# Second layer's weights applied inside the last gather, and the last pass's end reordered

## The diff under test

In the third layer the rows that go to the table are now `relu(layernorm(x))` itself, written by ScalarE with no matmul (`row2`). The multiplication by `wl2` is applied to a tile's weighted sum when the tile is finished in the last gather (`summed`: two transposes, a copy, four matmuls in `ps_m`), and `moments` reads `ps_m`; it is called four rounds later than before. In the end of the last pass the second half of the group of tiles 20 to 22 is put together with the second half of the last group (`end`), the count blocks of both are loaded to other buffers (`end_block` lies over the gather's buffers), and tile 24's product comes after the first half of the group of tiles 20 to 22.

```diff
@@ -335,6 +335,9 @@
         last_block = [wreg[:, KH * HID + b * HW // 2:KH * HID + (b + 1) * HW // 2].bitcast(BF16) for b in range(NB)]
+        end_block = [G[:, :, :].rearrange("p b f -> p (b f)").bitcast(BF16)[:, b * HW:(b + 1) * HW] for b in range(4)]
+        SUMS5 = (len(GROUPS) - 2) * T
+        assert GROUPS[-2] == range(T - 5, T - 2) and GROUPS[-1] == range(T - 2, T)
         assert UPPER + RING * 3 * D // 2 <= 9600 and KH * HID + NB * HW // 2 <= 3 * KH * HID
@@ -649,15 +652,38 @@
             uses = [len(range(b, len(PASS) * BLOCKS, NB)) + LATER[b] for b in range(NB)]
-            for j, group in enumerate(GROUPS):
+            def block_to(to, s, q, hb):
+                a, z = HALVES[hb]
+                t = tile_at(q)
+                sp.dma_start(to[:, 0:(z - a) * P], adj_ranked[hb][t * P:(t + 1) * P, :]).then_inc(s, 16)
+            for j, group in enumerate(GROUPS[:-2]):
                 for hb, (a, z) in enumerate(HALVES):
                     for b, q in enumerate(group):
-                        t = tile_at(q)
                         w(sp, L["ro"]["sums"], j * T + a)
                         sp.wait_ge(ranked[b], 16 * uses[b])
-                        sp.dma_start(last_block[b][:, 0:(z - a) * P], adj_ranked[hb][t * P:(t + 1) * P, :])\
-                            .then_inc(ranked[b], 16)
+                        block_to(last_block[b], ranked[b], q, hb)
                         uses[b] += 1
+            sp.wait_ge(L["ro"]["sums"], SUMS5)
+            for b in range(4):
+                sp.wait_ge(ranked[b], 16 * uses[b])
+                block_to(last_block[b], ranked[b], T - 5 + b, 0)
+                uses[b] += 1
+            sp.wait_ge(acc_done, 3 * PER_PASS)
+            sp.wait_ge(kept, 32)
+            block_to(end_block[3], kept, T - 1, 0)
+            for b in range(3):
+                sp.wait_ge(ranked[b], 16 * uses[b])
+                block_to(end_block[b], ranked[b], T - 5 + b, 1)
+            sp.wait_ge(L["ro"]["sums"], SUMS5 + HALF_T)
+            sp.wait_ge(ranked[3], 16 * uses[3])
+            block_to(last_block[0], ranked[3], T - 2, 1)
+            sp.wait_ge(kept, 48)
+            block_to(last_block[1], kept, T - 1, 1)
@@ -1131,23 +1157,18 @@
-            def evacuated2(t):
-                act.wait_ge(S["mm"], t + 1)
+            def row2(t):
                 act.wait_ge(ln_ready, 2 + TI + t)
-                act.activation(H[:, t, 0:D], product_bank(t)[:, 0:D], ACT.Identity, scale=rstd[:, t:t + 1])\
-                    .then_inc(S["out"], 1)
+                act.activation(H[:, t, 0:D], x[:, t, :], ACT.Relu, bias=nmr[:, t:t + 1], scale=rstd[:, t:t + 1]).then_inc(S["out"], 1)
             for t in range(T):
                 act.wait_ge(ln_var, 2 + TI + t)
                 act.activation(std[:, t:t + 1], std[:, t:t + 1], ACT.Sqrt).then_inc(ln_std, 1)
-                w(act, S["mm"], t - 1)
-                act.wait_ge(S["turned"], t + 1)
-                act.activation(tile_T[:, t % 2, 0:D], turning_bank(t)[:, 0:D], ACT.Copy).then_inc(S["lhs"], 1)
                 if t not in (0, HALF_T):
-                    evacuated2(t - 1)
+                    row2(t - 1)
                 if t in (HALF_T - 1, T - 1):
-                    evacuated2(t)
+                    row2(t)
@@ -1164,10 +1185,20 @@
-            for q in range(T):
+            def root6(q):
                 t = tile_at(q)
                 act.wait_ge(ln_var, 2 + TI + T + q)
                 act.activation(std[:, t:t + 1], std[:, t:t + 1], ACT.Sqrt).then_inc(ln_std, 1)
+            def summed_turned(q):
+                act.wait_ge(L["t2"]["turned"], q + 1)
+                act.activation(tile_T[:, q % 2, D:2 * D], ps_m[:, 0:D], ACT.Copy).then_inc(L["t2"]["lhs"], 1)
+            def rows6(q):
+                t = tile_at(q)
                 act.wait_ge(ln_ready, 2 + TI + T + q)
@@ -1180,6 +1211,13 @@
                 act.activation(last_part(q, 0), ps_m[:, D:2 * D], ACT.Copy).then_inc(S["part1"], 1)
+            summed_turned(0)
+            for q in range(T):
+                root6(q)
+                rows6(q)
+                if q + 1 < T:
+                    summed_turned(q + 1)
             second6(T - 1)
@@ -1462,10 +1471,6 @@
                             mm.then_inc(ds["used"], 1)
-                        if after and hb:
-                            after(s)
-                if after:
-                    after(None)
                 pe.wait_ge(ds["out"], (d + 1) * T)
@@ -1480,23 +1485,7 @@
-            def turn2(t, bank, free):
-                S = L["t2"]
-                pe.wait_ge(S["centred"], t + 1)
-                w(pe, S["lhs"], free)
-                for k in range(KD):
-                    mm = pe.transpose(bank[:, k * P:(k + 1) * P], tile_in[:, t % 2, k * P:(k + 1) * P], ident[:, :])
-                return mm
-            def multiply2(t, bank, free):
-                S = L["t2"]
-                pe.wait_ge(S["lhs"], t + 1)
-                w(pe, S["out"], free)
-                for k in range(KD):
-                    mm = pe.matmul(bank[:, 0:D], tile_T[:, t % 2, k * P:(k + 1) * P], wl2[:, k, :], start=k == 0, stop=k == KD - 1)
-                return mm
-            dense(4, after_dense(L["t2"], PASS[4], turn2, multiply2))
-            pe.wait_ge(L["t2"]["out"], T)
+            dense(4)
@@ -1539,7 +1528,23 @@
-            for q in range(T):
+            def summed(q):
+                t, S2 = tile_at(q), L["t2"]
+                pe.wait_ge(acc_done, first_round(5) + ready_at(q))
+                w(pe, S["part1"], q)
+                for k in range(KD):
+                    mm = pe.transpose(ps_m[:, k * P:(k + 1) * P], acc256[:, t, k * P:(k + 1) * P], ident[:, :])
+                mm.then_inc(S2["turned"], 1)
+                pe.wait_ge(S2["lhs"], q + 1)
+                for k in range(KD):
+                    mm = pe.matmul(ps_m[:, 0:D], tile_T[:, q % 2, D + k * P:D + (k + 1) * P], wl2[:, k, :],
+                                   start=k == 0, stop=k == KD - 1)
+                mm.then_inc(S2["mm"], 1)
+            def multiplied(q):
                 t = tile_at(q)
@@ -1550,13 +1555,41 @@
                 mm.then_inc(S["mm"], 1)
+            summed(0)
+            for q in range(T):
+                multiplied(q)
+                if q + 1 < T - 1:
+                    summed(q + 1)
                 for j, g in enumerate(GROUPS[:-1]):
                     if q == g[-1] + 1:
                         group(j, 0)
-                    if q == min(g[-1] + 3, T - 1):
+                    if q == g[-1] + 3 and j < len(GROUPS) - 2:
                         group(j, 1)
-            group(len(GROUPS) - 1, 0)
-            group(len(GROUPS) - 1, 1)
+                if q == T - 2:
+                    summed(T - 1)
+            def end(hb, made, sources):
+                a, z = HALVES[hb]
+                for t in range(a, z):
+                    if (t - a) % 2 == 0:
+                        pe.wait_ge(S["made"], made + min(t - a + 2, HALF_T))
+                    for b, (q, block) in enumerate(sources):
+                        for m in range(3):
+                            mm = pe.matmul(dense_out(t), block[:, (t - a) * P:(t - a + 1) * P], last_part(q, m),
+                                           start=b == 0 and m == 0 and (t - a) % 2 == 0, stop=b == len(sources) - 1 and m == 2,
+                                           skip_group_check=True)
+                    mm.then_inc(S["sums"], 1)
+            pe.wait_ge(S["part3"], T)
+            pe.wait_ge(ranked[3], 16 * (uses[3] + 1))
+            pe.wait_ge(kept, 48)
+            end(0, SUMS5, [(T - 2, last_block[3]), (T - 1, end_block[3])])
+            for b in range(3):
+                pe.wait_ge(ranked[b], 16 * (uses[b] + 1))
+            pe.wait_ge(ranked[3], 16 * (uses[3] + 2))
+            pe.wait_ge(kept, 64)
+            end(1, SUMS5 + HALF_T, [(T - 5 + b, end_block[b]) for b in range(3)] + [(T - 2, last_block[0]), (T - 1, last_block[1])])
@@ -2143,18 +2176,16 @@
                 ve.wait_ge(ln_std, 2 + TI + t)
-                ve.reciprocal(rstd[:, t:t + 1], std[:, t:t + 1]).then_inc(ln_ready, 1)
+                ch.link(ve.reciprocal(rstd[:, t:t + 1], std[:, t:t + 1]))
+                ve.scalar_tensor_tensor(out=nmr[:, t:t + 1], in0=mv[:, t, 0:1], scalar=-1.0, in1=rstd[:, t:t + 1],
+                                        op0=ALU.mult, op1=ALU.mult).then_inc(ln_ready, 1)
             def tile2(t):
-                S = L["t2"]
                 ve.wait_ge(ds["out"], PASS[4] * T + t + 1)
                 ch.link(ve.bn_stats(stats[:, t, :], x[:, t, :]))
                 ch.link(ve.bn_aggr(mv[:, t, :], stats[:, t, :]))
                 ve.tensor_scalar(std[:, t:t + 1], mv[:, t, 1:2], EPS, None, ALU.add).then_inc(ln_var, 1)
-                w(ve, S["turned"], t - 1)
-                ve.tensor_scalar(tile_in[:, t % 2, 0:D], x[:, t, :], mv[:, t, 0:1], 0.0, ALU.subtract, ALU.max)\
-                    .then_inc(S["centred"], 1)
```

(41 more changed lines are left out.)

## The computation

```python
# third: a weighted sum over 100000 edges
h = jnp.maximum(_layernorm(x, axis=-1), 0.0)
xw = h @ L2_gnn_weight
msgs = edge_weight[:, None] * xw[src]
x = x + relu(segment_sum(msgs, dst))
# fourth: degree-normalised sum of nodes and edge features
h = jnp.maximum(_layernorm(x, axis=-1), 0.0)
agg_h = segment_sum((h * norm_out[:, None])[src], dst)
agg_e = segment_sum(edge_attr_64, dst)
x = x + relu(concatenate([agg_h, agg_e]) @ L3_gnn_weight * norm_in[:, None] + bias)
```

## The kernel as it stood

| what | value |
|---|---|
| device time, median of 3 runs | 2727.65 us (2726.73 to 2732.61) |
| the profiled execution's own time | 2731.91 us |
| its span | 2729.9 us |
| TensorE (PE) busy | 2012.1 us (74%) |
| VectorE (DVE) busy | 1607.7 us (59%) |
| GpSimd (POOL) busy | 1508.4 us (55%) |
| ScalarE (ACT) busy | 549.2 us (20%) |
| mean DMA rate | 166 GB/s |

### One profiled run, no edit

How to read it: one execution, slowest core, us unless ns; L and a number is a source line. 1 busy time by engine, 2 the same in 40 slices (tenths; PEclk the granted TensorE clock), 3 DMA queues, 4 the chain that set the end, 5 groups by cost and what they waited for, 6 DMA issues and landing times.

```text
span 2729.9 us, 32404 instructions
## 1 busy us (share of the span) xinstructions
PE 2012.1 (74%) x10914; PEld 1294.1 (47%) x10968; DVE 1607.7 (59%) x2953; ACT 549.2 (20%) x1121; POOL 1508.4 (55%) x1487
## 2 busy tenths in 40 slices
PE   4999355546743988997999999888999315654565
PEld 3555243434313877543444444336887214543454
DVE  8793666653356878025687888754023555565663
ACT  1344133322124433321111111020012000100100
POOL 0145777777774432237677777700012777777753
PEclk9999555558876999998999999999999557877777
DMA  4335566674436987137777887813333334444452
GB/s 135 123 141 177 169 168 162 166 185 150 144 108 201 320 289 270 58 122 226 232 248 248 246 255 249 238 48 132 100 103 98 102 105 151 147 129 151 128 124 88
DMA packets 244436, 452.89 MB, mean 166 GB/s; under 512 B 117900, under 2 KB 148116, under 8 KB 237489
## 3 DMA queue, kind: packets, MB, share of 16 engines
q0 software_dynamic: 88016, 283.11, 34.8%
q1 hardware_dynamic: 62494, 109.50, 11.9%
q10 hardware_dynamic: 93764, 58.28, 7.1%
HBM read 357.41 MB, written 93.43 MB: 165 GB/s over the span
## 4 chain that ended last, share of the span: by engine, by line
PE 18%; POOL 12%; DMA 10%; DVE 8%; issue 7%; DVEq 1%; ACT 0%; SPq 0%; POOLq 0%; ACTq 0%
POOL G L799 12%; DMA G<-table_hp,idx 5%; PE ps_o L1458 5%; PE ps_o L1410 4%; DMA G<-table,idx 4%; DVE acc L1800 3%; PE ps_T L1458 2%; DVE acc L1794 2%; PE ps_o L1366 2%; DVE H L2217 1%; PE ps_T L1537 1%; PE ps_o L1537 1%; PE ps_T L1393 1%; DMA wreg<-adj_ranked 1%; DVE acc L1835 1%
## 5 line engine op out<-in xcount | busy, mean ns | idle before, releaser
L799 POOL DMA_INDIRECT G<-table,idx x832 | 844.9, 1015 | 259.0 <-issue 208.7
L1800 DVE TENSOR_TENSOR acc<-acc,G 128x256 f32 (+1 forms) x832 | 465.4, 559 | 345.6 <-DMA G<-table,idx 172.9
L799 POOL DMA_INDIRECT G<-table_hp,idx x416 | 430.0, 1034 | 141.7 <-issue 87.4
L1410 PE MATMUL ps_o<-x,wreg 128*128 128x512 bf16 x1832 | 408.1, 381 | 9.9 <-DVE x L2075 4.0
L1794 DVE SCALAR_TENSOR_TENSOR acc<-G,wt,acc 128x256 f32 x416 | 201.6, 485 | 215.0 <-DMA G<-table,idx 148.5
L1410 PEld LDWEIGHTS ps_o<-x,wreg 128*128 128x128 bf16 x1875 | 184.1, 98 | 239.0 <-issue 20.1
L1458 PE MATMUL ps_o<-acc,G 128*128 128x256 bf16 x1700 | 264.4, 273 | 0.0
L731 POOL DMA_INDIRECT table<-H,node_of x25 | 24.0, 962 | 315.0 <-ACT H L1138 314.7
L1547 PE MATMUL ps_m<-ident,H 128*128 128x128 f32 x50 | 14.0, 373 | 225.2 <-ACT H L1172 225.2
L1273 PE MATMUL ps_o<-wreg 128*128 128x100 bf16 x588 | 117.7, 370 | 82.5 <-DVE wreg L1911 82.5
L1220 PE MATMUL ps_o<-wreg,tile_T 128*128 128x512 f32 x400 | 177.9, 595 | 0.0
(11 more groups left out here) (303 smaller groups left out, 2964.4 us busy)
## 6 DMA issues: line engine op xcount, KB each, us to landing
table<-G ACTq DMA_DIRECT2D x25, 1024.0 KB, 4.0
wreg<-adj_ranked SPq DMA_DIRECT2D x63, 384.0 KB, 4.6
G<-table,idx POOLq DMA_INDIRECT x832, 2.8
adj<-wreg ACTq DMA_DIRECT2D x13, 800.0 KB, 5.4
adj_ranked<-G SPq DMA_DIRECT2D x25, 416.0 KB, 6.9
G<-adj_ranked SPq DMA_DIRECT2D x25, 416.0 KB, 3.2
wreg<-adj_ranked SPq DMA_DIRECT2D x25, 416.0 KB, 5.3
adj<-acc ACTq DMA_DIRECT2D x12, 800.0 KB, 5.9
```

The source lines that it names most:

```text
L799: po.indirect_dma_start(out=gathered(width, h, u), out_offset=None, in_=table, in_offset=bass.IndirectOffsetOnAxis(ap=idx[:, kind, r:r + 1 ...
L1410: mm = pe.matmul(sum_bank(j, t)[:, :], piece_of(m, n, z - a)[:, b, (t - a) * P:(t - a + 1) * P], set_part(SETS[j][n - 1 - b], k), start=b ...
L1800: return ve.tensor_tensor(view[:, t, :], view[:, t, :], row, ALU.max if kind == "max" else ALU.add)
```

## On the chip

New time over old: 0.9913, so faster.

The change took the kernel from 2728.18 us (median of 4 runs, the three of the table before and one more, 2726.73 to 2732.61) to 2705.18 us (4 runs, 2703.34 to 2706.77), a ratio of 0.9913 with a 95% interval of 0.9901 to 0.9925. The profiled execution took 2705.32 us, its span is 2703.4 us.

What follows compares the result with a forecast made beforehand. TensorE was to bound the dense pass's second half, GpSimd's issue the gather, and block loads to stand on the end's path. 16 - 7 + 12 = 21 us off 2727.65 gave about 2706 us; no range, slower case about 2740 us.

Steps and rivals of the forecast that it cites:

- The dense pass, 16 us forecast: Dense pass feeding the third layer: 14 us leave TensorE's path, 2 us more behind it; gather starts about 16 us earlier.
- 13 insertions: Dense pass, second half: 0.22 us of transposes and 0.86 us of matmuls per tile leave TensorE's path, 14 us in all.
- the gain behind the pass would be small: Behind the dense pass: 12 more tiles lose their matmuls, but VectorE and scatters nearly keep that pace; only 2 us counted.
- The gather, 7 us longer forecast: Last gather: GpSimd's issue is the limit, but part of VectorE's stalls for TensorE comes through, adding 7 us.
- The step that failed: Gather: VectorE stalls some 4 us behind a group's matmuls; GpSimd runs only eight rounds ahead, so part comes through.
- the strongest way that was named to a slower kernel: Gather: VectorE stalls at most tiles, some 1.5 us each reaching GpSimd; 40 us against 28 gained, about 2740 us.
- The end, 12 us forecast: After the gather: block loads and scatter queueing leave, the last tile's chain is more exposed; net 12 us gained.
- three loads of count blocks off the path: End: block loads of 4.30, 4.00 and 4.30 us, about 5.2 us each with issue, leave the path, nearly 16 us.
- output scatters that no longer queue up: End: the output scatters no longer queue up, which gives 4 us.
- the last tile's chain: End: the last tile's chain behind the first group's half lies some 8 us more exposed.

## Review

### Why the prediction held, and where its parts did not

The main cause of the measured gain is the dense pass that feeds the third layer, shortened by 16.2 us (243.1 to 226.9 us from its first matmul to the first gather). With the weights moved and the end left in its old order the same stretch took 226.8 us; with the end reordered alone it stayed at 243.5 us. So the weights do it, not the end.

The total was forecast at 2706 us (21 us off 2727.65, which is 2706.65) and came out at 2705.2 us, but only one of the three terms was sized right. The other two were off by 9 and 6 us, in opposite directions, so that the total came so near is in part luck.

*The dense pass, 16 us forecast, 16.2 measured.* 13 insertions of a tile's transposes and matmuls in the second half, 1.08 us each, were said to leave TensorE's path (14 us), and 2 us more behind the pass. The matmuls of the pass ran from 1869.18 to 2089.51 us before and from 1867.48 to 2073.93 us after: 13.9 us less. From there to the first gather it was 22.7 us and is 20.5 us. That the gain behind the pass would be small was foreseen too: with TensorE out of the way, VectorE's copies and moments set nearly the same pace, 1.53 us from scatter to scatter where it was about 1.6 us.

*The gather, 7 us longer forecast, 2.4 us shorter measured.* The step that failed: VectorE was to wait some 4 us for TensorE wherever a group's matmuls stand ahead of a tile's multiplication, and since GpSimd runs only eight rounds ahead, part of each such stall was to come through to it. Neither half held. VectorE's moments waited 1.4 us in all for TensorE. And when they were called four rounds earlier, so that VectorE waited 87.3 us, the gather took only 1.7 us more, GpSimd's idle time was the same (122.5 us against 122.8), and VectorE's own idle time before its folds fell from 199.6 to 112.3 us. GpSimd sets the pace with an issue every 1.3 us; VectorE, which folds a waiting row in 0.7 us, mostly waits for rows to land, and a stall of a few us takes the place of such waits. The same run rules out the strongest way that was named to a slower kernel, stalls at most tiles that add 40 us.

Why the gather became shorter was not isolated, and the 2.4 us are hardly more than what kernels with the same gather differ by: it took 527.7 to 530.3 us in four kernels with the weights moved and the moments late, 532.7 and 534.3 us in the two with the weights as before. The mean issue was 974 ns after and 979 ns before, 967 to 978 ns in the other kernels with the weights moved and 982 ns with the end reordered alone, and 5 ns times some 400 issues are 2 us; what makes an issue shorter stays open.

*The end, 12 us forecast, 6.2 measured.* The prediction took three loads of count blocks off the path, nearly 16 us with their issue, gave 4 us more for output scatters that no longer queue up, and took back 8 us for the last tile's chain. With the end reordered alone the first output left 21.1 us sooner, so the 20 us were about the right size, but most of them came from elsewhere. The third load began at 2695.42 us, after the first output at 2689.76 us, beside scatters that followed one another with 0.30 us between them, so it cost the kernel before no time. TensorE's gap for the first load stayed, 4.2 us against 5.4, since with the end reordered alone the last tile's chain fills it; only the gap for the second, 4.7 us, went. The largest part is the order of the matmuls: before, the second half of the group of tiles 20 to 22, 14.4 us in the chain of waits, stood ahead of the first output, and now it lies behind it, beside the scatters.

```profile
2665.85 6.48 PE ps_T L1537 x36
2672.33 7.88 PE ps_o L1537 x72
```

The term that was missing is a new wait. In the changed kernel a finished tile's multiplication by the weights stands in TensorE's order ahead of the matmuls of a group. TensorE sat idle for 6.83 us until VectorE had folded that tile's last round, and began the second half of tiles 16 to 19 at 2605.37 us, 19.3 us before the last gather issue; in the kernel before it was 32.1 us before it (at 2612.84 us). Only when that half was done could the blocks of tiles 20 to 22 be loaded into the same buffers, and by then the load that the group waited for took 11.13 us, beside the last gathers. In TensorE's timeline of the changed kernel (in brackets what ended its idle time) these are the steps:

```profile
2602.34 0.69 PE L1538 MATMUL ps_m<-ident,acc 128*128 128x128 f32 x2 [6.83 <-DVE acc L1827]
2603.50 2.08 PE L1542 MATMUL ps_m<-wreg,tile_T 128*128 128x256 f32 x4 [0.47 <-ACT tile_T L1197]
2605.37 6.73 PE L1526 MATMUL ps_T<-acc,wreg 128*128 128x256 bf16 x48
2611.93 10.64 PE L1526 MATMUL ps_o<-acc,wreg 128*128 128x256 bf16 x96
...
2634.83 6.01 PE L1526 MATMUL ps_T<-acc,wreg 128*128 128x256 bf16 x36 [10.43 <-DMA wreg<-adj_ranked]
```

The group of tiles 20 to 22 began 10.2 us after the last gather issue, where it had begun 0.2 us before it. With its three blocks loaded early into free memory it began 1.9 us before that issue, the first output left 13.5 us sooner after it, and the kernel took 2688.94 us, 16 us less than the changed kernel: that wait is shown to be the price. The load also took longer there, as the DMA issues of the changed kernel between 2615 and 2665 us show (KB each, median us to landing):

```profile
wreg<-adj_ranked SPq DMA_DIRECT2D x4, 416.0 KB, 9.6
G<-adj_ranked SPq DMA_DIRECT2D x3, 384.0 KB, 4.6
...
G<-adj_ranked SPq DMA_DIRECT2D x1, 416.0 KB, 3.7
```

Four blocks sent together at the last gather issues took 9.6 us to land (median of the four); the next four, sent from 2635.05 us on, behind the gathers, took 3.7 us for the first and 4.6 us for the others. But running beside gathers is not enough to explain it. With the end reordered alone the same four blocks were sent some 14 us before the last gather issue, beside the gathers too, and took 6.0 us:

```profile
wreg<-adj_ranked SPq DMA_DIRECT2D x4, 416.0 KB, 6.0
```

The Trainium skill, in "DMA: Bandwidth & Descriptors", section "Issuing engines are not separate DMA queues", says that transfers issued by different engines run on the same 16 DMA engines and interleave. Loads that go slower beside gathers would agree with it, but no run here isolates that sharing. In the changed kernel the gathers themselves took 7.6 us to land between 2620 and 2625 us and 3.1 us between 2600 and 2615 us; what makes this last stretch slow stays open.

The last tile's chain, which was forecast to lie some 8 us more exposed, was 6.0 us: from the start of the group of tiles 20 to 22 to the first output it took 29.4 us in the changed kernel and 23.4 us with the end reordered alone. Before, it was 45.0 us. So the end adds up as 21.6 us gained by the order, 6.0 us given back to that chain and 10.4 us to the late start: 5.2 us up to the first output, and 1.0 us behind it.

That the output scatters would no longer queue up at the end, for 4 us, was wrong. They queue from the first to the last, 40.1 us from the first scatter to the end before and 39.2 us after. With 120 of the last half's 180 matmuls left out that stretch was still 40.2 us. So what sets the end is when the first output leaves.

### What to carry to other kernels

Work that is taken off one engine's path and put into an in-order queue elsewhere brings its waits along: look at what stands behind it in that queue, and at which buffer release and load hang on that, rather than at the queue's spare time. Where a train of equal issues runs without gaps to the end, the end is set by when the first may leave; a chain of waits that is drawn through another engine beside it can mislead, and what a stall costs in a ring of buffers is best judged by the engine that paces the ring, and by how long the stalled one waits there anyway. And a total that fits says little about its terms: compare by stages.

### What the runs showed that had not been expected

Waits of 87.3 us in all put on VectorE in the gather made it 1.7 us longer and GpSimd's idle time no longer. The same four blocks of 416 KB took 9.6 us to land when sent at the last gather issues and 6.0 us when sent some 14 us before the last one. A load on the chain of waits, the third at the end of the kernel before, began after the first output and cost nothing. And the two parts of the change, worth 12.3 and 19.8 us alone by the stages, gave 24.8 us together; one more edit, the early load, brought the stretch from the dense pass to the end from 835.9 to 822.6 us.
